# Four-layer graph kernel: slot probabilities and a tile's queries in PSUM for VectorE's products, and a tile's products issued after the weighting of the last one

**Profiler page.** One profiled execution on the slowest core, in us unless ns is written; L12 is line 12 of the kernel. 1 busy time (PEld: TensorE's weight loads), 2 busy tenths in 40 slices (PEclk: granted clock), 3 DMA queues, 4 the chain that ended last, 5 costly groups with the idle time before them and its releaser, 6 DMA issues.

```text
span 1396.6 us, 14014 instructions
## 1 busy us (share of the span) xinstructions
PE 678.6 (49%) x3705; PEld 488.0 (35%) x3739; DVE 950.6 (68%) x2666; ACT 667.8 (48%) x1325; POOL 998.1 (71%) x1002
## 2 busy tenths in 40 slices
PE   0000000000000246758888736988886469889962
PEld 0000000000000123445666623756655337656652
DVE  6698878886923431848888665978776637656744
ACT  3744343431030254536676535766674346656641
POOL 1667777777676765777777757777777677777775
PEclk9999999999999999889999957999999679999985
DMA  9888878782157335345443315322323153334221
GB/s 285 306 273 268 280 230 270 260 278 62 36 179 210 84 102 166 127 138 196 164 147 112 123 36 138 111 80 80 109 48 111 41 140 110 81 82 112 48 51 42
DMA packets 98362, 199.56 MB, mean 143 GB/s; under 512 B 18213, under 2 KB 43817, under 8 KB 93673
## 3 DMA queue, kind: packets, MB, share of 16 engines
q1 hardware_dynamic: 65368, 113.26, 23.6%
q0 software_dynamic: 32912, 85.36, 22.7%
HBM read 172.85 MB, written 25.71 MB: 142 GB/s over the span
## 4 chain that ended last, share of the span: by engine, by line
POOL 53%; issue 22%; DVE 10%; DMA 8%; ACT 4%; PE 3%; POOLq 0%; DVEq 0%; SPq 0%
POOL adj_groups L658 35%; POOL work L597 8%; POOL table L626 4%; DMA work<-table,early_slots 3%; DVE rows L1366 3%; POOL work L637 3%; POOL sorted_rows L607 2%; POOL out_dram L626 2%; DMA adj_groups<-table,rows 1%; DVE found_at L1327 1%; ACT hs_rows L1020 1%; DVE work L1669 1%; DMA rows<-in_x_dram 1%; DMA adj_groups<-in_adj_dram 1%; DVE work L1661 1%
## 5 line engine op out<-in xcount | busy, mean ns | idle before, releaser
L658 POOL DMA_INDIRECT adj_groups<-table,rows x516 | 532.9, 1033 | 162.6 <-issue 156.0
L597 POOL DMA_INDIRECT work<-table,early_slots x256 | 246.1, 961 | 121.7 <-issue 112.2
L894 PE MATMUL ps_acc<-hs_rows,pT 128*128 128x128 f32 x1728 | 245.8, 288 | 45.2 <-ACT pT L1145 30.2
L894 PEld LDWEIGHTS ps_acc<-hs_rows,pT 128*128 128x128 f32 x1728 | 221.2, 201 | 58.9 <-ACT pT L1145 41.1
L1607 DVE CUSTOM_DVE_ANT_0 work<-ps_big,adj_groups 128x512 f32<-128x512 f32 x216 | 147.7, 686 | 89.9 <-ACT adj_groups L1130 60.6
L1035 ACT ACTIVATE hT<-adj_groups,minus_half 128x4096 bf16<-128x4096 int32 x32 | 118.7, 3708 | 160.8 <-DMA adj_groups<-in_adj_dram 160.7
L1327 DVE FIND_INDEX8 found_at<-ones,adj_groups 128x8 uint32<-128x520 int32 x256 | 176.5, 690 | 0.0
L1145 ACT ACTIVATE pT<-ps_big 128x512 f32<-128x512 f32 x216 | 127.7, 591 | 35.0 <-PE ps_big L882 34.6
L882 PEld LDWEIGHTS ps_big<-ident,work 128*128 128x128 f32 x864 | 113.6, 148 | 87.6 <-issue 76.4
L715 PE MATMUL ps_big<-onehot_b,before_b 128*128 128x400 bf16 x2 | 0.8, 514 | 292.9 <-DVE onehot_b L1395 292.9
L882 PE MATMUL ps_big<-ident,work 128*128 128x128 f32 x864 | 137.0, 284 | 1.7 <-issue 0.2
(11 more groups left out here) (220 smaller groups left out, 1314.0 us busy)
## 6 DMA issues: line engine op xcount, KB each, us to landing
adj_groups<-in_adj_dram SPq DMA_DIRECT2D x32, 2048.0 KB, 9.5
adj_groups<-mask SPq DMA_DIRECT2D x18, 1024.0 KB, 5.3
mask<-adj_groups SPq DMA_DIRECT2D x9, 1024.0 KB, 4.4
adj_groups<-table,rows POOLq DMA_INDIRECT x516
hs_rows<-table SPq DMA_DIRECT2D x12, 512.0 KB, 6.5
work<-table,early_slots POOLq DMA_INDIRECT x256
rows<-sorted_rows SPq DMA_DIRECT2D x1, 2304.0 KB, 16.0
table<-hs_rows SPq DMA_DIRECT2D x4, 512.0 KB, 6.4
```

What stands on the lines that cost most here:

```text
L597: pool.indirect_dma_start(early_rows[:, b, k, :], None, tables[0], bass.IndirectOffsetOnAxis(ap=early_slots[:, b, k:k + 1], axis=0))\
L658: pool.indirect_dma_start(gathered[k % 3][:, s * width:(s + 1) * width], None, tables[layer], bass.IndirectOffsetOnAxis(ap=rows[:, t, s:s ...
L894: mm = pe.matmul(ps_acc[:, 0:D], pT[:, g % 2, b * P:(b + 1) * P], hs[:, j, :], start=(j == 0), stop=(j == T - 1))
```

**Timings so far.**

- time, median of 3 runs: 1398.1 us (1395.17 to 1399.68)
- profiled execution: 1398.41 us, its span 1396.6 us
- busy: PE, DVE, ACT, POOL: 678.6, 950.6, 667.8, 998.1 us
- chain that ended last: POOL 53%, issue 22%, DVE 10%, DMA 8%
- its largest line: POOL L658 (gather of slots) 35%

**Task.**

```python
x = x + maxpool(relu(ln(x)), adj)                # layer 0: maximum over the neighbours' rows
h = relu(ln(x)); q, k, v = h @ Wq, h @ Wk, h @ Wv
x = x + mlp(softmax(q @ k.T, where adj) @ v)     # layer 1
h = relu(ln(x))
e = leaky(((h * W[0]) @ h.T) + b[0], 0.2)
x = x + softmax(e where adj == 1) @ h            # layer 2
h = relu(ln(x)) @ W3
e = leaky((h @ a1)[:, None] + (h @ a2)[None, :], 0.2)
x = x + elu(softmax(e where adj > 0) @ h)        # layer 3
```

**Patch.** ScalarE copies each sparse tile's query into PSUM (layers 1 and 2), where VectorE reads it; the exponents of the slots are written to PSUM rather than to SBUF. Each has one place instead of one per tile or two, so ScalarE first waits until the last tile is weighted. In a step, VectorE's order is now weigh, chunk, take, sum, products, scores; it was products, chunk, scores, weigh, take, sum.

```diff
+    def places(self, g):
+        return [k for k, at in enumerate(self.start) if g == max(at - 1, self.start[k - 1] + 2 if k else at - 1)]
...
-        prob_s = sb("prob_s", [P, 2, SLOTS])
+        query_p, probs_p = ps_e[:, 0:D], ps_e[:, 256:256 + WIDE]
...
+        q_placed = probs_ready[3]
...
+                    def place_query(k):
+                        act.wait_ge(gather_used, LONGER + NS * (layer - 1) + k)
+                        if layer == 1 and k == 0:
+                            act.wait_ge(q_copied, LONGER + GROUPS)
+                        if layer == 2:
+                            act.wait_ge(q_made, k + 1)
+                        act.activation(query_p, q_rows[:, plan.sparse[k], :], ACT.Copy).then_inc(q_placed, 1)
                     def slot_exponents(k):
                         act.wait_ge(slot_scores, NS * (layer - 1) + k + 1)
+                        if layer == 3:
+                            act.wait_ge(gather_used, LONGER + NS * (layer - 1) + k)
-                        act.activation(prob_s[:, k % 2, 0:slots], score_s[:, k % 2, 0:slots], ACT.Exp, bias=negmax_s[:, k % 2, :],
+                        act.activation(probs_p[:, 0:slots], score_s[:, k % 2, 0:slots], ACT.Exp, bias=negmax_s[:, k % 2, :],
                                        accum_out=denom_s[:, k % 2, :]).then_inc(slot_probs, 1)
...
+                        if layer < 3:
+                            for k in plan.places(g):
+                                place_query(k)
                         for k in plan.begins(g - 1):
                             slot_exponents(k)
...
-                        if k == 0:
-                            dve.wait_ge(q_copied, LONGER + GROUPS)
-                        if layer == 2:
-                            dve.wait_ge(q_made, k + 1)
+                        dve.wait_ge(q_placed, NS * (layer - 1) + k + 1)
                         passed[k] = step.mark(dve.tensor_tensor(
-                            w, slot_rows(k)[:, :, 0:D], q_rows[:, t:t + 1, :].to_broadcast([P, slots, D]), ALU.mult))
+                            w, slot_rows(k)[:, :, 0:D], query_p.unsqueeze(1).to_broadcast([P, slots, D]), ALU.mult))
...
                         dve.tensor_tensor(w, slot_rows(k)[:, :, 0:D],
-                                          prob_s[:, k % 2, 0:slots].unsqueeze(2).to_broadcast([P, slots, D]), ALU.mult)\
+                                          probs_p[:, 0:slots].unsqueeze(2).to_broadcast([P, slots, D]), ALU.mult)\
                             .then_inc(gather_used, 1)
...
-                        for k in plan.begins(g):
-                            products(k)
+                        for k in plan.begins(g - 2):
+                            weigh(k)
                         if 0 <= g - 1 < CHUNKS:
                             chunk_scores(g - 1)
-                        for k in plan.begins(g):
-                            scores_of(k)
                         if g >= 8 and g % 8 == 0 and g // 8 <= ND:
                             row_maximum(g // 8 - 1)
-                        for k in plan.begins(g - 2):
-                            weigh(k)
                         for f in plan.takes(g):
                             if plan.order[f] not in plan.dense:
                                 take(f)
                         for k in plan.begins(g - 2):
                             sum_slots(k)
+                        for k in plan.begins(g):
+                            products(k)
+                            scores_of(k)
```

**After the run.** Faster: a run takes 2.5% less time than it did.

The changed kernel takes 1364.17 us (median of 4 runs, 1361.09 to 1365.37), beside 1398.89 us for the kernel before on the same chip: ratio 0.9753, 95% interval 0.9728 to 0.9778, so 2.5% or some 34 us faster. The profiled execution has a span of 1362.2 us.

A forecast was written before the change was run, and what follows sets the result against it. GpSimd's back-to-back indirect DMA issues were taken to set the end in layers 1 to 3. Ending their stretching was worth about 45 us, four fifths coming through: 36 us less, 1362 us, range 1346 to 1386.

The forecast's parts named there:

- GpSimd sets the end, and stretched issues cost it 37 to 48 us: Layers 1 to 3: back-to-back indirect DMA issues on GpSimd set the end; ending their stretching saves 37 to 48 us.
- reading the operand from PSUM costs VectorE nothing, and the copies of the queries are cheap: VectorE's weightings and products keep their length (1138 ns); ScalarE's 46 copies of about 0.3 us add 14 us.
- four fifths of about 45 us come through: Layer 3 gains its third in full, layers 1 and 2 less because dense chunks occupy PE: 36 us less, 1362 us.
- the single place in PSUM adds a handshake that costs: Layers 1 and 2: a ScalarE-VectorE handshake for each tile, products later in the step, reduces the gain; no separate size.
- The rival of a slower end: Broadcast PSUM operand still stretches GpSimd; ScalarE's waits delay chunk work 0.3 us for each of 46 tiles: 1412 us; slower 0.07.

**Why the prediction was right, and where its sum was rough.**

**The main cause.** Most of the gain comes from GpSimd's issues of indirect DMAs, which are no longer held up by VectorE's multiplies. With the copied query and the exponents put back into SBUF and all else left as changed, the kernel took 1389.4 us (ratio to the kernel before 0.9949); with them in PSUM it takes 1364.2 (0.9753). By the ratios that is 27 of the 34 us. (Operands in PSUM with the old order were not run.) In the trace of before every one of the 80 issues over 1.1 us in layers 1 to 3 began inside such a multiply, one of 1.21 us stretching an issue to 1.88 us; with the operands in PSUM none of the 619 issues of these layers is over 1.1 us, though 96 still begin inside a multiply, and GpSimd is busy 948.1 us instead of 998.1.

The Trainium skill has this in its page "SBUF — State Buffer", section "Who interferes with whom": a VectorE instruction with two SBUF inputs takes its second input through the read interface that it shares with GpSimd, and contends with a GpSimd instruction that reads SBUF. The trace agrees as far as it goes: an indirect issue takes its indices from a column in SBUF, and beside these multiplies it is held with two SBUF inputs and free with one. The same section reports that a VectorE operation on two tensors was not seen to stall a DMA, and infers that it leaves free what the making of descriptors needs; for indirect DMAs the traces here show that it holds up the issue, by up to 1.2 us in layers 1 to 3, and which of its SBUF accesses is held they do not show.

**Step: GpSimd sets the end, and stretched issues cost it 37 to 48 us.** Right. The excess, what the issues over 1.1 us take beyond the 0.945 us of an unstretched one, was 49.7 us by count in layers 1 to 3, and GpSimd's busy time fell by 50.0. The lower figure, 37, came from taking the early stage's mean of 961 ns as unstretched. It is not: eight of its 256 issues last over 1.1 us, and seven of them, at 352 to 371 us, begin inside other operations of VectorE on SBUF operands, which the prediction did not look for. Without the 4.2 us of excess of the eight that mean is 945 ns, and the same sum gives 45 us.

**Step: reading the operand from PSUM costs VectorE nothing, and the copies of the queries are cheap.** Right: the weighting's multiply took 1138 ns before and 1132 after, and the 46 copies took 0.28 us each, 13 us of ScalarE's time (forecast: 14). The kernel with the copies, their waits and both operands in SBUF (1389.4 us) is where the kernel with the new order alone is (1390.7 us), so the price of copies and waits is nil within the measurement.

**Step: four fifths of about 45 us come through.** The total is right, by an estimate that was not derived, and two parts of it were off. First, the place of the operands brought 27 us, not 36. Layer 3 gave its share in full, as forecast, though that share was a quarter of the stretching and not a third: 12.5 us of stretching went and the layer became 14.3 us shorter (273.9 to 259.6). In layer 1, 22.1 us went, GpSimd's waits for others rose from 9.2 to 22.2, and the layer became 8.6 us shorter; in layer 2, 15.1 us went, the waits rose by 5.2, and it became 10.6 us shorter. The reason that the prediction gave for layers 1 and 2, a TensorE that is busy for three quarters of the time, does not tell them from layer 3: in the kernel before it is busy for 73%, 75% and 78% of the three layers. GpSimd's waits in layer 1 of the kernel after, in us in total:

```profile
POOL table L630 <- ACT h_s L1077: 16.3, 7, 4.3
POOL adj_groups L662 <- DVE work L1677: 10.4, 8, 1.9
```

In layer 1 of the kernel before there was no wait of the second kind, and this was the first:

```profile
POOL table L626 <- ACT h_s L1073: 10.7, 5, 4.1
```

A faster GpSimd reaches the stores of finished rows before they are made, and the gather buffers before they are weighted. Second, the prediction gave the new order no gain, and it named it only as a cost ("products later in the step"). The order alone, in the kernel before, gave 0.43% (0.28 to 0.58), 6 us. It takes VectorE's waits for gathered slots (76 us before, 56 after) from the front of a step, where the chunk and the weighting stood behind them, but its waits for exponents rose from 40 to 84 us, and what gives the 6 us is not shown. The two errors have opposite signs and nearly cancel. That the forecast of 1362 us came within 3 us is luck to that extent.

**Step: the single place in PSUM adds a handshake that costs.** Not with the order of the change, by the two kernels just compared. With another order it seems to: with the products moved back in front of the chunk the kernel took 1370.6 us (ratio 0.9817), and VectorE waits 19.9 us for the copied query rather than 3.7. Its wait for exponents rose too, by 10 us, so the handshake's part is not isolated. Two places per operand, which would loosen it, were not tried: they would lie in the same bank, where ScalarE would write while VectorE reads, and all banks are in use. The Trainium skill, page "PSUM — Partial Sum Buffer", section "Terms", states that two engines that access one bank and the same 32 partitions of it at once collide, which is an error; no run here shows it.

**The rival of a slower end** (a broadcast PSUM operand still holds up GpSimd) fell: issues that begin inside a multiply average 0.953 us after the change.

**Left open.** What sets the pace of layers 1 and 2 once the issues are free. The last dense chunk of layer 1 starts 233.7 us into the layer before and 233.0 us after, so that the layer became shorter only behind it; that points to the chain of the dense chunks through TensorE, ScalarE and VectorE. But in layer 2 the last chunk comes 8.1 us earlier (226.8 and 218.7 us), so there the chunks had waited for something that the change took away. This is argued from two traces, and no run took it apart. Why the order helps layers 1 and 3 (by 3 and 5 us in one trace each) and not layer 2 (1 us longer) is open too; in layer 3 part of it is that fewer issues happen to fall into a multiply (12.5 us of excess before, 9.5 with the order alone).

**What to carry to other kernels.**

Where GpSimd issues indirect DMAs back to back and its issues in the profile come in two lengths, look at what VectorE runs when the long ones begin. If it is an operation on two SBUF tensors, try the smaller operand in PSUM; here that left the operation as long as it was (1138 and 1132 ns). Count the stretching layer by layer and compare it with GpSimd's other waits: here it came back one to one only in the layer where GpSimd's other waits did not grow, and half the cure brought more than half of the gain of layers 1 and 2. Within a step, it is worth a try to put work that waits for a transfer behind work that others wait for (0.4% here with all the order changed, and the reason is not shown).

**What the runs showed of the hardware that was not expected.**

- The hold goes one way here. In the trace of before 80 of the 115 multiplies began while an issue was running, and they took no longer than the others (1.345 us against 1.346 at 128x1152), nor did the running issues (0.955 us on average, none over 1.012).
- A held issue ends 0.82 us after the multiply, wherever in the multiply it began (91 of 101 lie between 0.81 and 0.87 us). An issue alone takes 0.945 us, so a held one behaves as if only its first 0.1 us had been done (an inference from the two times). An issue that begins near the end of a multiply is therefore hardly longer than usual, and what a multiply can cost GpSimd is, by the same sum, at most its own length less about 0.1 us. The longest issue of layers 1 to 3 took 2.11 us; the longest of the trace, inside an addition of 4.42 us, took 4.51.
- Two SBUF inputs are not the whole condition. In the trace of before an issue of 1.22 us begins at 352.22 us inside an operation of 0.56 us with one SBUF input (TENSOR_SCALAR, 128x768), and one of 1.12 us at 367.78 us inside a copy (128x512); both end 0.81 to 0.82 us after it. These are two cases, and they were not taken further.
- VectorE's reductions of one SBUF operand (1.8 us on average over the slots) and its chunk operation (0.69 us, one operand in PSUM) stretch no issue of layers 1 to 3 over 1.1 us. Its short operations on two SBUF operands (0.29 us at 128x128) stretch none that far either; whether they hold one up by a tenth or two was not measured.
